# Graph network kernel: SP's node-block transfers stand two steps later in its message-stage program

## The chip, the cores and the metric

The kernel runs on one core of one Trainium2 chip. The metric is the device time of one execution in microseconds, given as the median of several runs. The five engines (PE = TensorE, DVE = VectorE, ACT = ScalarE, POOL = GpSimd, SP = SyncE) each run a program of their own and meet at semaphores; SP computes nothing, it issues transfers.

## The reference, cut to what matters

A graph of 100,000 nodes with 96 features and 25,000 edges passes through four residual layers (`x = x + layer(relu(layernorm(x)))`). The stage that the change touches belongs to the third layer:

```python
node_feat = _mlp(x, W_node, b_node, g_node, beta_node)
edge_feat = _mlp(edge_attr, W_edge, b_edge, g_edge, beta_edge)
row, col = (edge_index[0], edge_index[1])
message = jnp.concatenate([x[row], x[col], edge_feat], axis=1)
message = _mlp(message, W_msg, b_msg, g_msg, beta_msg)
agg = jax.ops.segment_sum(message, col, num_segments=node_feat.shape[0])
return agg + node_feat
```

`_mlp` is a matmul with bias, a relu and a batch norm over all rows. Edges are sorted by their target `col`.

## The kernel before, in words

The work is a row of stages, each a block of engine programs that ends with a barrier. The message stage does two things side by side in 50 steps.

**Edges.** A step takes one group of 500 edges, as 4 tiles of 125 rows. GpSimd gathers the source and target rows of `x2` (8 indirect transfers, `gather_both`, L1378). VectorE normalises them (`stats`, `invert`, `apply`, L255 to L290), with a root taken by ScalarE in between. TensorE transposes and multiplies, ScalarE copies and applies relu, and the sums per target go to `U`. Each group needs three small transfers of SP, all with 125 rows: ROW (L1454), the group's target numbers on every row, which VectorE's `same_target` (L316) compares; E4 (L1457), the 4 edge attributes, which TensorE transposes first (L1560); and keep (L1475), the store of the group's base rows `B` (125 x 384 numbers), which VectorE makes in three instructions (L1647 to L1651) two steps after it has normalised the group.

**Nodes.** The 98 blocks of 1,024 nodes (97 full ones) are treated in 49 pairs, two blocks a step (`blocks`, L1436). For a block SP loads FT (L1467, 96 rows of features) and XN (L1470, 128 rows of `x2`), ScalarE applies the batch norm's affine (`affine_of`, L1487, the instruction at L1494), TensorE turns the rows back (`turn_rows`, L1534), VectorE adds them to XN (`add_rows`, L1608, the instruction at L1617), and SP stores the result (L1462). FT, XN and the store move 384 KB each.

Each engine runs `step(at)` for every group with the lags written out by hand (`at.back(lag)` is the item `lag` steps earlier). `free(eng, sem, at, ring)` waits until the item `ring` places earlier is used up, `landed` and `left` wait for a transfer. Rings of ROW, E4, B, FT and XN have R = 4 slots. All of SP's transfers go into one hardware queue, q1, in program order, and SP stops at a wait with everything behind it. GpSimd's gathers have a queue of their own, q0; both are served by the same 16 DMA engines. ScalarE and TensorE issue no transfers in this stage.

The order that the change touches, before, in SP's step n: ROW and E4 of group n; the stores of pair n-2; FT and XN of pair n, for each block FT, then a wait until the store of the block 4 places earlier has landed, then XN; and keep of group n-4. On the other engines in their step n:

- ScalarE: relu of group n-1, the affine of pair n's first block, the copy of E4's transpose, the root of group n, and later the affine of the second block.
- VectorE: `same_target` of group n, `add_rows` of pair n-1 in four halves spread over the step, `stats`, `invert` and `apply` of group n, and, just ahead of the last half of `add_rows`, the base rows of group n-2.
- GpSimd: the gathers of group n, once the base rows of group n-4 are made.

Of the kernel before, what the change touches and what calls it, by code (L numbers as in the profile page):

```python
# [88 lines left out]
def pipeline(eng, items, depth, step, me=None):  # L89

    head = 2 * R
    tail = max(head, (items - 1) // R * R)
    for i in range(head):
        before = me.n if me else 0
        step(At(i // R, i % R))
    per_turn = R * (me.n - before) if me else 0
    count = me.n if me else 0
    if tail > head:  # L100
        with eng.Fori(head // R, tail // R) as t:
            if me:
                me.base, me.n = per_turn * (t - head // R), count
            for r in range(R):
                step(At(t, r))
    if me:
        me.base, me.n = 0, count + per_turn * (tail - head) // R
    for i in range(tail, items + depth):
        step(At(i // R, i % R))


def ready(eng, sem, at):

    eng.wait_ge(sem, at.n + 1)


def free(eng, sem, at, ring):

    if not (at.fixed and at.n < ring):
        eng.wait_ge(sem, at.n - ring + 1)  # L120
# [7 lines left out]
def left(eng, sems, at, each=16):  # L128

    if not (at.fixed and at.turn == 0):  # L130
        eng.wait_ge(sems[at.slot], each * at.turn)


def build(nc, A, out):
# [28 lines left out]
    with ctx:  # L163
# [74 lines left out]
        def sp_seen(sp):  # L238

            sp.sem_inc(sp_gate, 1)  # L240
# [55 lines left out]
        def is_item(at, items):  # L296
            return not at.fixed or 0 <= at.n < items

        def one_group(groups, g):
            return groups[:, bass.ds(g, 1), :, :].rearrange("p g u k -> p (g u) k")  # L300

        def edge_row(src, g):

            return src.rearrange("(a n) -> a n", a=1)[:, bass.ds(g * GE, GE)].to_broadcast([EP, GE])
# [776 lines left out]
        def shape(at):  # L1081

            return (TAILP, TAILG) if at.fixed and at.n == FULL else (NP, NG)

        def one_block(table, at):
            P, G = shape(at)
            return block_view(table, at.n, P, G)

        def f_block(at, P, G):

            rows = f_table[D * at.n:D * at.n + D, :] if isinstance(at.n, int) else f_table[bass.ds(D * at.n, D), :]
            return rows.rearrange("f (g n) -> f g n", g=NG)[:, 0:G, 0:P]
# [311 lines left out]
        with ExitStack() as c:  # L1404
# [31 lines left out]
            def blocks(at):  # L1436

                pair = [At(2 * at.turn + (2 * at.slot + i) // R, (2 * at.slot + i) % R) for i in range(2)]
                return [b for b in pair if is_item(b, NB)]

            def half_done(b, h):

                return 2 * b.n + h + 1

            with nc.Block() as block:
                @block.sync
                def _(sp):
                    sp.wait_ge(s_one, R + 3)

                    def step(at):  # L1450
                        if is_item(at, GR):
                            free(sp, s_same, at, R)
                            sp_seen(sp)
                            sp.dma_start(ROW[at.slot][:, :], edge_row(A["dst"], at.n)).then_inc(s_row[at.slot], 16)  # L1454
                            free(sp, s_et, at, R)
                            sp_seen(sp)
                            sp.dma_start(E4[at.slot][:, :, 0:4], one_group(e4_groups, at.n)).then_inc(s_e4[at.slot], 16)  # L1457
                        for b in blocks(at.back(2)):
                            P, G = shape(b)
                            sp.wait_ge(s_o, half_done(b, 1))  # L1460
                            sp_seen(sp)
                            sp.dma_start(one_block(out, b), XN[b.slot][0:P, 0:G, :].rearrange("p g f -> p (g f)")).then_inc(s_on[b.slot], 16)  # L1462
                        for b in blocks(at):
                            P, G = shape(b)
                            free(sp, s_fa, b, R)
                            sp_seen(sp)
                            sp.dma_start(FT[b.slot][:, 0:G, 0:P], f_block(b, P, G)).then_inc(s_ft[b.slot], 16)  # L1467
                            left(sp, s_on, b)
                            sp_seen(sp)
                            sp.dma_start(XN[b.slot][0:P, 0:G, :].rearrange("p g f -> p (g f)"), one_block(x2, b)).then_inc(s_xn[b.slot], 16)  # L1470
                        o = at.back(R)
                        if is_item(o, GR):
                            ready(sp, s_b, o)
                            sp_seen(sp)
                            sp.dma_start(one_group(keep_groups, o.n), B[o.slot][:, :, :]).then_inc(s_keep[o.slot], 16)  # L1475
                    pipeline(sp, GR, R, step)
                    for k in range(R):
                        sp.wait_ge(s_keep[k], 16 * ((GR - 1 - k) // R + 1))
                        sp.wait_ge(s_on[k], 16 * ((NB - 1 - k) // R + 1))
# [504 lines left out]
```

## Time and profile before

| | |
|---|---|
| median of 3 runs | 4519.23 us (4516.45 to 4535.53) |
| the profiled execution's own time | 4515.98 us |
| its span | 4513.9 us |
| PE / DVE / ACT / POOL busy, share of the span | 74% / 67% / 27% / 73% |
| message stage | about 2430 to 3140 us of the span |

The profile is one execution. Times within it are in microseconds from the span's start; busy times leave out instructions that only issue transfers. The DMA share is the mean busy share of the core's 16 DMA engines. An idle time is put down to what ended it, the last thing waited for.

### The profile page before, as it was taken

What the parts mean: (1) busy time and instruction counts of PE and PEld (TensorE: products, weight loads), DVE (VectorE), ACT (ScalarE), POOL (GpSimd) and SP (SyncE); (2) the same over time, 40 slices, a digit from 0 to 9 for tenths busy, and PEclk for the clock granted to TensorE, in tenths of its full rate; (3) what the DMA queues carried; (4) which work ended last, traced back from release to release, by engine and by line L of the source; (5) the groups of instructions that cost most, each with busy time, mean ns of one, the idle gap of its engine ahead of it and who ended that gap; (6) DMA issues with size and microseconds to landing.
All of it is one profiled execution on the core that took longest, in us unless ns stands there. A gap on an engine that the chain in (4) does not pass through costs nothing. (4 is left out here: it accounts for less than half of the span.)

```text
span 4513.9 us, 73295 instructions
## 1 busy us (share of the span) xinstructions
PE 3330.5 (74%) x19317; PEld 2710.4 (60%) x19317; DVE 3010.3 (67%) x10661; ACT 1202.6 (27%) x2191; POOL 3282.5 (73%) x2418
## 2 busy tenths in 40 slices
PE   6768888679965388888984888888653587767654
PEld 1466777556765377777773555555653576767653
DVE  8878888656632289999995666665654455555554
ACT  0112222223300034444442444444000344443000
POOL 3788878778668766776765777775787888886687
PEclk9878888767755589999997777777555556666555
DMA  9456655733211155555554888886222333332221
GB/s 325 122 104 117 118 120 116 77 79 76 60 24 27 31 177 185 192 189 191 191 186 125 228 227 227 231 228 179 61 58 47 84 79 79 79 77 54 59 59 46
DMA packets 600954, 556.86 MB, mean 123 GB/s; under 512 B 441520, under 2 KB 488358, under 8 KB 600051
## 3 DMA queue, kind: packets, MB, share of 16 engines
q1 hardware_dynamic: 377425, 383.29, 29.8%
q0 software_dynamic: 198400, 95.15, 12.4%
q10 hardware_dynamic: 24994, 77.00, 5.2%
q14 instruction: 97, 0.79, 0.1%
q8 instruction: 38, 0.62, 0.1%
HBM read 344.50 MB, written 249.89 MB: 132 GB/s over the span
## 5 line engine op out<-in xcount | busy, mean ns | idle before, releaser
L1389 POOL DMA_INDIRECT l_x<-x_table,l_idx x400 | 510.9, 1277 | 208.3 <-issue 111.1
L1389 POOL DMA_INDIRECT l_x<-out_dram,l_idx x400 | 528.2, 1321 | 131.1 <-issue 108.8
L520 POOL DMA_INDIRECT x_table<-l_tot,l_to x200 | 401.1, 2006 | 103.8 <-issue 56.8
L1172 POOL TENSOR_TENSOR n_c<-n_x,n_mean 128x768 f32<-128x768 f32 x196 | 288.0, 1469 | 226.6 <-PE n_pt L1239 140.1
L259 DVE BATCH_NORM_STATS2 l_st<-l_x 125x6 f32<-125x96 f32 x1000 | 174.3, 245 | 355.6 <-DMA l_x<-out_dram,l_idx 229.3
L615 PEld LDWEIGHTS l_plook<-deg_h,l_hot 128*125 128x125 f16 x3200 | 317.0, 152 | 89.2 <-issue 89.0
L615 PE MATMUL l_plook<-deg_h,l_hot 128*125 128x196 f16 x3200 | 325.9, 269 | 38.9 <-DVE l_sq L733 25.6
L502 POOL DMA_INDIRECT l_x<-in_x_dram,dst_i x200 | 250.7, 1253 | 139.1 <-DMA l_x<-in_x_dram,dst_i 75.6
L873 POOL DMA_INDIRECT out_dram<-l3b_o,l3b_idx x200 | 251.6, 1258 | 111.1 <-issue 101.0
L873 POOL DMA_INDIRECT out_dram<-l2b_x,l2b_idx x200 | 251.8, 1259 | 110.0 <-issue 107.2
L873 POOL DMA_INDIRECT agg_table<-l1b_h,l1b_idx x200 | 254.4, 1272 | 91.7 <-issue 59.7
L1175 POOL TENSOR_TENSOR n_c<-n_c,n_rstd 128x768 f32<-128x768 f32 x196 | 288.0, 1469 | 35.3 <-POOL n_c L1172 35.1
L1266 PE MATMUL n_pz<-WsT,n_h 97*128 97x96 f32 x1566 | 304.1, 276 | 3.5 <-ACT n_h L1195 3.5
L1267 PE MATMUL n_pz<-n_ag,ident 128*128 128x96 f32 x1566 | 306.4, 278 | 0.0
L931 POOL DMA_INDIRECT l_x<-x_table,l_idx x200 | 253.3, 1267 | 68.8 <-issue 56.7
L1266 PEld LDWEIGHTS n_pz<-WsT,n_h 97*128 97x128 f32 x1566 | 248.4, 194 | 52.6 <-issue 48.0
L1819 PE MATMUL l_pt<-ident,l_c 125*96 125x125 f32 x400 | 95.0, 418 | 238.7 <-DVE l_c L280 238.7
L284 ACT ACTIVATE l_w<-l_w,eps_col 125x8 f32<-125x8 f32 (+1 forms) x150 | 44.2, 294 | 834.0 <-DVE l_w L269 834.0
L857 PE MATMUL l2b_pcar<-carry,l2b_pick 100*125 100x97 f32 x800 | 183.4, 423 | 111.8 <-DVE l2b_pick L847 111.6
L857 PE MATMUL l3b_pcar<-carry,l3b_pick 100*125 100x104 f32 x800 | 183.5, 423 | 110.8 <-DVE l3b_pick L847 110.8
L857 PE MATMUL l1b_pcar<-carry,l1b_pick 100*125 100x96 f32 x800 | 181.4, 422 | 112.8 <-DVE l1b_pick L847 112.8
L1239 PE MATMUL n_pt<-ident,n_c 128*96 128x128 f32 x1566 | 193.1, 277 | 90.0 <-POOL n_c L1175 90.0
(265 smaller groups left out, 8855.8 us busy)
## 6 DMA issues: line engine op xcount, KB each, us to landing
n_x<-x_table SPq DMA_DIRECT2D x194, 384.0 KB, 3.0
x_table<-in_x_dram SPq DMA_DIRECT2D x16, 2343.8 KB
n_ag<-agg_table SPq DMA_DIRECT2D x97, 384.0 KB, 4.2
x_table<-n_x SPq DMA_DIRECT2D x97, 384.0 KB
f_table<-n_f ACTq DMA_DIRECT2D x97, 384.0 KB
n_ft<-f_table SPq DMA_DIRECT2D x97, 384.0 KB
out_dram<-n_x SPq DMA_DIRECT2D x97, 384.0 KB, 5.9
agg_table<-zeros ACTq DMA_DIRECT2D x48, 768.0 KB, 4.2
```

The source lines that it names most:

```text
L502: pool.indirect_dma_start(X[:, t, :], None, A["x"], bass.IndirectOffsetOnAxis(ap=dst_i[:, t:t + 1], axis=0)).then_inc(s_gat[g % R], 16)
L520: pool.indirect_dma_start(x1, bass.IndirectOffsetOnAxis(ap=to[g % R][:, u:u + 1], axis=0), TOT[g % R][:, u, :], None, compute_op=ALU.add). ...
L615: last = pe.matmul(plook[0:EP, u, k * LH:(k + 1) * LH], H[:, k, j, u * EP:(u + 1) * EP], deg_h[:, s, j, :], start=(j == 0 and s == 0), sto ...
L857: last = pe.matmul(self.pcar[k][:, u * self.w:(u + 1) * self.w], self.pick[k][:, h, u, :], carry[:, h, 0:self.w], start=(h == 0), stop=(h ...
L873: pool.indirect_dma_start(table, bass.IndirectOffsetOnAxis(ap=idx[at.slot][:, u:u + 1], axis=0), rows[at.slot][:, u, :], None, bounds_chec ...
L931: pool.indirect_dma_start(X[at.slot][:, u, :], None, x1, bass.IndirectOffsetOnAxis(ap=idx[at.slot][:, u:u + 1], axis=0)).then_inc(s_gat[at ...
L1172: pool.tensor_tensor(C[k][0:P, 0:G, :], src[at.slot][0:P, 0:G, :], over_row(T.mean, P, a, G), ALU.subtract).then_inc(s_d, 1)
L1175: pool.tensor_tensor(C[k][0:P, 0:G, :], C[k][0:P, 0:G, :], over_row(T.rstd, P, a, G), ALU.mult).then_inc(s_c, 1)
L1239: last = pe.transpose(p[:, g // 4, (g % 4) * P:(g % 4 + 1) * P], C[at.pair()][0:P, g, :], ident[0:P, 0:P])
L1266: pe.matmul(pZ[0:P, g // 4, to], H1[o.pair()][:, g, 0:P], WsT[:, :], start=True, stop=False)
L1267: last = pe.matmul(pZ[0:P, g // 4, to], ident[0:P, 0:P], AG[o.slot][0:P, g, :], start=False, stop=True)
L1389: pool.indirect_dma_start(X[at.slot][:, h * GT + u, :], None, table, bass.IndirectOffsetOnAxis(ap=idx[at.slot][:, h, u:u + 1], axis=0)).th ...
```

## The change

In SP's step n the stores of finished node blocks are now those of pair n-4 (before n-2), and the loads are those of pair n-2 (before n). ROW, E4 and keep stay where they were: groups n, n and n-4. The waits of each transfer stay the same.

```diff
@@ -1455,12 +1455,12 @@
                             free(sp, s_et, at, R)
                             sp_seen(sp)
                             sp.dma_start(E4[at.slot][:, :, 0:4], one_group(e4_groups, at.n)).then_inc(s_e4[at.slot], 16)
-                        for b in blocks(at.back(2)):
+                        for b in blocks(at.back(4)):
                             P, G = shape(b)
                             sp.wait_ge(s_o, half_done(b, 1))
                             sp_seen(sp)
                             sp.dma_start(one_block(out, b), XN[b.slot][0:P, 0:G, :].rearrange("p g f -> p (g f)")).then_inc(s_on[b.slot], 16)
-                        for b in blocks(at):
+                        for b in blocks(at.back(2)):
                             P, G = shape(b)
                             free(sp, s_fa, b, R)
                             sp_seen(sp)
```

## Rows read from the trace of the kernel before

**Rows 1.** Table of stretches, message stage: length, busy times (instructions), PE clock, DMA share, GB/s

```profile
core 0: us, PE busy (x) PEld busy (x) DVE busy (x) ACT busy (x) POOL busy (x), PEclk, DMA share, GB/s
2430.00:3140.00 710.00, 576.43 (x2730) 389.70 (x2731) 457.20 (x1388) 299.24 (x440) 510.90 (x400) 0.74 0.79 221
```

**Rows 2.** Waits from 2370 to 3150: total us, times, longest

```profile
ACT n_fa L1494 <- DMA n_ft<-f_table: 160.9, 48, 14.2
...
DVE l_same L316 <- DMA l_row<-in_dst_dram: 101.6, 43, 4.7
...
DVE l_rstd L289 <- ACT l_w L284: 75.2, 45, 3.2
...
DVE l_st L259 <- DMA l_x<-x_table,l_idx: 33.4, 12, 13.7
```

**Rows 3.** Timeline of SP's issues in one step: start, duration, line, transfer

```profile
2725.21 0.32 SPq L1475 DMA_DIRECT2D keep_rows<-l_base  x1
2725.86 4.21 SPq L1454 DMA_DIRECT2D l_row<-in_dst_dram  x1
2730.32 2.10 SPq L1457 DMA_DIRECT2D l_e<-in_edge_attr_dram  x1
2732.82 2.82 SPq L1462 DMA_DIRECT2D out_dram<-n_x  x2
2735.99 0.36 SPq L1467 DMA_DIRECT2D n_ft<-f_table  x1
```

**Rows 4.** Timeline of the computing engines in that step and the one before it

```profile
2712.08 1.25 ACT L1494 ACTIVATE n_fa<-n_ft,node_ac 96x1024 f32<-96x1024 f32 x1 [3.96 <-DMA n_ft<-f_table]
...
2718.06 0.56 DVE L1651 TENSOR_TENSOR l_base<-l_base,l_x 125x384 f32<-125x384 f32 x1
...
2722.13 0.59 PE L1560 MATMUL l_pe<-ident,l_e 125*5 125x125 f32 x4 [0.69 <-DMA l_e<-in_edge_attr_dram]
...
2726.37 1.24 ACT L1494 ACTIVATE n_fa<-n_ft,node_ac 96x1024 f32<-96x1024 f32 x1 [3.81 <-DMA n_ft<-f_table]
...
2732.50 0.56 DVE L1651 TENSOR_TENSOR l_base<-l_base,l_x 125x384 f32<-125x384 f32 x1
...
2732.98 0.55 DVE L1617 TENSOR_TENSOR n_x<-n_po,n_x 128x384 f32<-128x384 f32 x1
...
2737.21 0.68 DVE L316 TENSOR_TENSOR l_same<-l_row,dst_f 125x500 f32<-125x500 int32 x1 [3.54 <-DMA l_row<-in_dst_dram]
...
2737.43 0.99 PE L1560 MATMUL l_pe<-ident,l_e 125*5 125x125 f32 x4 [1.08 <-DMA l_e<-in_edge_attr_dram]
...
2741.27 1.24 ACT L1494 ACTIVATE n_fa<-n_ft,node_ac 96x1024 f32<-96x1024 f32 x1 [3.88 <-DMA n_ft<-f_table]
```

**Rows 5.** Table of stretches, two single microseconds of that step

```profile
2728.00:2729.00 1.00, 0.87 (x2) 0.24 (x2) 0.58 (x2) 1.00 (x4) 0.69 (x2) 1.00 1.01 243
...
2733.00:2734.00 1.00, 1.00 (x6) 1.00 (x6) 0.67 (x4) 1.00 (x2) 0.01 (x1) 0.50 0.40 137
```

**Rows 6.** Groups of instructions, GpSimd's gathers from 2430 to 3110: busy, mean ns, idle before

```profile
L1389 POOL DMA_INDIRECT l_x<-x_table,l_idx x390 | 498.5, 1278 | 205.2 <-issue 108.1 <-DVE l_base L1651 71.8 <-DVE l_idx L1376 25.4
```

**Rows 7.** Timeline at the stage's start

```profile
2429.67 0.29 SPq L1454 DMA_DIRECT2D l_row<-in_dst_dram  x1
...
2434.66 0.68 DVE L316 TENSOR_TENSOR l_same<-l_row,dst_f 125x500 f32<-125x500 int32 x1 [4.67 <-DMA l_row<-in_dst_dram]
...
2435.77 0.99 PE L1560 MATMUL l_pe<-ident,l_e 125*5 125x125 f32 x4 [10.47 <-DMA l_e<-in_edge_attr_dram]
...
2436.94 1.24 ACT L1494 ACTIVATE n_fa<-n_ft,node_ac 96x1024 f32<-96x1024 f32 x1 [14.15 <-DMA n_ft<-f_table]
```

**Rows 8.** SP's own waits, at the stage's end

```profile
SPq L1478 <- DMA keep_rows<-l_base: 3.0, 1, 3.0
```

**Rows 9.** Table of stretches, single microseconds at the stage's start and end

```profile
2430.00:2431.00 1.00, 0.00 (x0) 0.00 (x0) 0.00 (x0) 0.00 (x0) 0.27 (x1) 0.50 0.12 36
...
3143.00:3144.00 1.00, 1.00 (x12) 1.00 (x11) 0.00 (x0) 0.24 (x1) 0.00 (x0) 1.00 0.45 108
```

## The prediction

> **What bounds the kernel now.** The first view is the table of stretches for the message stage: of 710 us TensorE is busy 576, GpSimd 511, VectorE 457, ScalarE 299, and the DMA engines move data 0.79 of the time [rows 1]. Nothing is full, so a loop of waits sets the pace. The second view, the waits, offers two candidates [rows 2]. VectorE stands 101.6 us, in 43 of the 50 steps, before `same_target` until the row of targets (ROW) has landed. ScalarE stands 160.9 us, 48 times, before the affine of a node block until the block's features (FT) have landed: once for each of the 49 pairs but one. VectorE's third wait, 75.2 us for the root, hangs on the second, since the root stands behind the first affine and the copy of the small attributes in ScalarE's program.
>
> Which of the two closes the loop is read from the timeline of one step [rows 3, 4]. Call T the moment when FT of a pair's first block lands, 2726.37. The affine starts, then come the copy, the root, `invert`, `apply`, an `add_rows` and three instructions of the base rows; the last of these ends at 2732.50 + 0.56 = 2733.06, T + 6.69. The last `add_rows` of that step starts at 2732.98 and SP can then issue the second store of finished nodes; FT of the next pair goes out at 2735.99 and lands at 2741.27, T + 14.90. ROW lands at 2737.21 and VectorE goes on at once, but it needs the root of that step, which needs the FT of 2741.27. So ROW's wait has slack behind it: the reader is to see that FT landing to FT landing is the loop, and that ROW's 3.54 us lie inside it.
>
> What fills T + 9.62 (FT issued) to T + 14.90? ROW was issued at 2725.86 and E4 at 2730.32, and they land only at 2737.21 and 2737.43 (the transpose of E4 starts then). The table of single microseconds shows how: at 2728 the DMA engines are busy 1.01 of the time at 243 GB/s, at 2733 only 0.40 at 137 GB/s, although ROW and E4 are both still under way [rows 5]. The transfers with 125 rows thus use about a third of the 16 engines, and stores and FT, which use all of them, end only when these few engines are through. From E4's landing to FT's are 3.84 us, for two stores and FT.
>
> Here a rule bears on the size. By the Trainium skill, DMA: Bandwidth & Descriptors, section Why a DMA increments its semaphore by 16 and not by 1, a transfer is split over the largest count up to 16 that divides the slowest dimension of both sides, and the lowest-numbered engines are used: 5 engines for 125 rows, always the same. The trace agrees, with 0.40 beside gathers. The price of this is worked out below.
>
> **The change part by part.** *Node stores and loads move two steps later in SP's program.* Their own waits set their moment: FT of pair k+1 stands behind the stores of pair k-1, which wait for the end of VectorE's step k, before and after. So the loop keeps its six transfers and T + 6.69.
>
> *ROW and E4, two instructions a step, go out two steps ahead of their use.* That takes VectorE's 101.6 us of waiting for ROW away, and TensorE's for E4. It is worth nothing by itself: what is late next is the root behind FT, and VectorE's idle time moves there.
>
> *The store of base rows (keep) moves too, relative to the loads.* It still stands at the end of an SP step and four groups back, but the loads before it now belong to pair k = n-2, so it stores base rows of group k-2, which VectorE makes in step k itself, ending at T + 6.69. Before, it was the group of two steps earlier and went out at 2725.21 without waiting [rows 3]. Behind this new wait SP queues keep, ROW, E4, both stores, FT: the whole next round. VectorE's buffer of base rows and GpSimd's gathers don't feel it: a gather waits for base rows four groups old, and GpSimd needs (498.5 + 108.1) / 390 x 8 = 12.4 us a step [rows 6], under either step time; its queue keeps its order. ScalarE issues no DMA in this stage.
>
> *What this costs.* Before, the three transfers with 125 rows use their few engines while the chain of T + 6.69 is computed; that cover is gone. After, none of them starts before T + 6.69 plus some 0.15 for the semaphore, T + 6.84, and stores and FT come behind. Prices from the quiet ends of the stage: ROW alone, issued at 2429.67, is used at 2434.66, 4.99 us later; E4 behind it at 2435.77, 1.1 later [rows 7]. The last keep alone makes SP wait 3.0 us [rows 8], of which about 1.2 pass before bytes move (ROW, issued at 2429.67, has moved little by 2431 [rows 7, 9]); so 1.8 us on the engines. In series: T + 6.84 + 1.8 + 4.99 + 1.1 = T + 14.7 for E4's landing, where it was T + 11.06; the loop grows by 3.7 us. The step before, from 2712.08 to 2726.37, has its base rows at 2718.62 (T + 6.54) and E4 at 2722.13 (T + 10.05) [rows 4]; there E4 would land at T + 14.58, 4.5 later. I take the mean, 4.1 us.
>
> Bounds: if keep hides wholly beside ROW, 1.8 less; if ROW, 125 x 500 numbers of 4 bytes, moves as fast as keep at the end, 250 KB at 108 GB/s = 2.3 us + 1.2 = 3.5 instead of 4.99 [rows 9], 1.5 less; with both, 0.8 us a step. The upper end adds keep's 1.2 in full and nothing else: 5.3 us. I take the series, because the 7.1 us from the end of ROW's issue (2725.86 + 4.21) to its landing in mid-stage show transfers waiting for each other.
>
> By the same page's Specifications an engine moves about 27 GiB/s; as an estimate, keep and ROW (192 and 250 KB) would need 442 KB / 5 engines = 3.0 us together, so 1.2 + 3.0 + 1.1 = 5.3 where the series has 7.9; the step would grow by 1.5 us and the kernel to about 4590.
>
> *Sum.* The first keep goes out with pair 2, the last FT is pair 48's: 46 intervals. 46 x 4.1 = 189 us. At the start FT of pair 0 now stands behind three ROWs and E4s instead of one: some 2 x 5 us later than 2436.94 by the prices above. It is hidden, since VectorE, done with its first instruction at 2435.34, waits 13.7 us for the first gather, to 2449 [rows 2, 7]; without that cover it would cost 10 us, once. The profiled execution took 4515.98, the median is 4519.23, 3.2 above it: 4515.98 + 189 + 3 = 4708, about **4705**.
>
> **The rivals.** *Faster: the ROW wait was the bound.* If keep, ROW and E4 didn't hold up the stores and FT (served beside them rather than ahead), E4 and ROW would drop out of the loop. FT, issued at about T + 10 as now, would land about 3.8 us later, T + 13.8, and the loop would shrink by some 1.1 us or more, down to GpSimd's 12.4: (14.29 was the interval before this one, 1.9 above it): 46 x 1.1 to 46 x 1.9 = 50 to 90 us, 4430 to 4470. For it: ROW's wait is real and in nearly every step. Against it: in [rows 5] few engines work while stores are due, and FT's landing follows E4's by about 4 us in both steps. It decides from the point where E4's landing is earlier than T + 11. The Trainium skill speaks for this one (same page, Rules for kernel authors: issue a DMA early, compute, wait late); the trace agrees that ROW has no slack on VectorE, and disagrees that this wait is the last to end. Chance 0.09.
>
> *No change.* The new wait costs what the queue's order gives back: at the lower bounds together with 0.8 us won by VectorE starting its step early. Within 20 us of 4519. For it: the bytes are the same, and SP's stalls in issuing ROW and E4 (4.21 and 2.10 us [rows 3]) vanish. Against it: those stalls lie in the shade of the chain. Chance 0.07.
>
> *The change not doing what it says* is excluded: ROW does go out two steps ahead, since its own waits are for groups four back.
>
> *Forecast,* slower: 0.84.
>
> **How the numbers follow.** Half a per cent, 23 us, is about what a measurement here can tell from no change. The forecast's own range is 0.8 to 5.3 us in 46 intervals, 4556 to 4763. I give 4565 to 4765: it leaves out the faster rival, the unchanged one and a small rest, about 0.2 together. Slower 0.84, same 0.07, faster 0.09.
>
> **What would show it.** In the changed profile VectorE's wait for ROW should be near nothing, ScalarE's for FT far above 160.9 us (by about 190), and SP should wait for the base rows some 5 to 8 us in nearly every step, where keep now follows its loads at once. The DMA share of the stage should fall to about 0.79 x 710 / 900 = 0.62, and the affines' spacing from about 14 to about 18 us. Step by step: a single microsecond around T + 5 to T + 7 with only gathers moving shows the lost cover; E4's landing between T + 13 and T + 16 shows the price. I am wrong if FT lands no later than T + 15 although keep went out after T + 6.7, or if another wait, the gathers' for instance, ends last.

## The result and the profile after

The changed kernel takes 4699.8 us (median of 4 runs, 4688.12 to 4706.27), the kernel before 4523.39 in the same comparison: ratio 1.0384, 95% interval 1.0351 to 1.0417, slower by 176 us. The forecast was 4705 in 4565 to 4765. One of the ten runs of the first experiment below fell in a slow state of the chip (4771.52 us, at a granted TensorE clock of 0.58); its ratio leaves that run out.

The table of stretches of the changed kernel, message stage (columns as in [rows 1]):

```profile
2430.00:3310.00 880.00, 585.24 (x2710) 409.07 (x2710) 450.38 (x1384) 294.22 (x438) 484.04 (x399) 0.70 0.65 177
```

The same work now takes some 170 us more, and every engine's busy time is about what it was. The DMA share fell from 0.79 to 0.65. TensorE's granted clock, a mean over its two levels of 1.2 and 2.4 GHz, fell from 0.74 to 0.70, with TensorE busy 585 of 880 us in place of 576 of 710; the chain from FT's landing to the base rows, in which TensorE has a part, still takes 6.5 us (below), so the clock is not what costs. The waits of the changed kernel, 2370 to 3350 (total us, times, longest):

```profile
DVE l_rstd L289 <- ACT l_w L284: 354.7, 48, 8.8
ACT n_fa L1494 <- DMA n_ft<-f_table: 350.3, 48, 21.2
POOL l_x L1389 <- DVE l_base L1651: 276.8, 46, 7.4
```

and SP's own, 2430 to 3350:

```profile
SPq L240 <- DVE l_base L1651: 366.1, 50, 10.9
```

Against [rows 2], VectorE's wait for ROW is down from 101.6 to 4.4 us (one wait, at the start), its wait for the root has grown from 75.2 to 354.7, and ScalarE's wait for FT from 160.9 to 350.3, by 189. SP stands 366 us, 7.3 a step, waiting for the base rows that keep stores. GpSimd waits for the same base rows, 276.8 us, which it had room for.

One step in the changed kernel's timeline, SP's issues and the instructions that answer to [rows 3, 4]:

```profile
2704.37 1.24 ACT L1494 ACTIVATE n_fa<-n_ft,node_ac 96x1024 f32<-96x1024 f32 x1 [6.75 <-DMA n_ft<-f_table]
...
2710.35 0.56 DVE L1651 TENSOR_TENSOR l_base<-l_base,l_x 125x384 f32<-125x384 f32 x1
...
2711.25 0.32 SPq L1475 DMA_DIRECT2D keep_rows<-l_base  x1
...
2711.91 0.38 SPq L1454 DMA_DIRECT2D l_row<-in_dst_dram  x1
2712.05 0.68 DVE L316 TENSOR_TENSOR l_same<-l_row,dst_f 125x500 f32<-125x500 int32 x1 [0.52 <-PE l_pu L1593]
2712.54 0.28 SPq L1457 DMA_DIRECT2D l_e<-in_edge_attr_dram  x1
...
2713.10 3.70 SPq L1462 DMA_DIRECT2D out_dram<-n_x  x2
...
2717.17 0.41 SPq L1467 DMA_DIRECT2D n_ft<-f_table  x1
...
2722.15 1.24 ACT L1494 ACTIVATE n_fa<-n_ft,node_ac 96x1024 f32<-96x1024 f32 x1 [6.83 <-DMA n_ft<-f_table]
```

With T = 2704.37, the base rows end at 2710.91 (T + 6.5), keep goes out at T + 6.9, FT only at T + 12.8, since the two stores need 3.70 us to be issued, and FT lands at T + 17.8. `same_target` starts without a wait for ROW. The table of single microseconds shows what the DMA engines do meanwhile:

```profile
2707.00:2708.00 1.00, 1.00 (x2) 0.00 (x0) 0.96 (x2) 0.20 (x1) 0.00 (x0) 0.50 1.03 250
2708.00:2709.00 1.00, 0.11 (x1) 0.00 (x0) 0.79 (x2) 0.00 (x0) 0.00 (x0) 0.50 0.55 136
2709.00:2710.00 1.00, 0.68 (x4) 0.69 (x5) 0.97 (x3) 0.00 (x0) 0.00 (x0) 0.50 0.03 7
2710.00:2711.00 1.00, 1.00 (x7) 1.00 (x6) 0.96 (x3) 0.74 (x1) 0.00 (x0) 0.50 0.00 0
2711.00:2712.00 1.00, 1.00 (x7) 1.00 (x7) 0.52 (x3) 0.97 (x2) 0.15 (x1) 0.50 0.00 0
2712.00:2713.00 1.00, 1.00 (x8) 0.98 (x7) 0.95 (x2) 0.50 (x1) 1.00 (x1) 0.50 0.29 78
2713.00:2714.00 1.00, 1.00 (x6) 0.90 (x5) 1.00 (x7) 0.00 (x0) 0.69 (x2) 0.50 0.25 43
```

They are full until T + 3.6 and busy half of the next microsecond, then do next to nothing for three (0.03, 0.00, 0.00), and then work at a share of 0.25 to 0.29, the worth of 4 to 5 of the 16 engines. GpSimd's gathers, which I had expected to run through the gap, stand still in it, because they wait for the same base rows.

### The profile page after: what moved, and what is told of

Its sections match the earlier page's. It is cut to its first block and busy times, and to the rows that moved or that the text cites. A ratio compares the mean times of both kernels' runs of the same rounds, so it can differ in the third digit from the quotient of the medians.

```text
span 4686.0 us, 73295 instructions
## 1 busy us (share of the span) xinstructions
PE 3340.3 (71%) x19317; PEld 2731.7 (58%) x19317; DVE 3004.2 (64%) x10661; ACT 1199.5 (26%) x2191; POOL 3257.2 (70%) x2418
## 5 line engine op out<-in xcount | busy, mean ns | idle before, releaser
L1389 POOL DMA_INDIRECT l_x<-x_table,l_idx x400 | 486.3, 1216 | 409.6 <-DVE l_base L1651 276.8
L931 POOL DMA_INDIRECT l_x<-x_table,l_idx x200 | 252.4, 1262 | 68.9 <-issue 56.7
L289 DVE RECIPROCAL l_rstd<-l_w 125x8 f32<-125x8 f32 (+1 forms) x150 | 28.8, 192 | 373.7 <-ACT l_w L284 373.7
```

What stands on the lines that cost most here:

```text
L931: pool.indirect_dma_start(X[at.slot][:, u, :], None, x1, bass.IndirectOffsetOnAxis(ap=idx[at.slot][:, u:u + 1], axis=0)).then_inc(s_gat[at ...
L1389: pool.indirect_dma_start(X[at.slot][:, h * GT + u, :], None, table, bass.IndirectOffsetOnAxis(ap=idx[at.slot][:, h, u:u + 1], axis=0)).th ...
```

## The experiments

Each ratio is to the kernel before, run beside it; it is worked out from the single runs and differs a little from the quotient of the medians. The theories: A, the added wait of keep holds up everything behind it in SP's queue, and its price is keep, ROW and E4 in series on few DMA engines; the others are named where they are used.

**Keep two steps later as well** (on the changed kernel):

```diff
-                        o = at.back(R)
+                        o = at.back(R + 2)
                         if is_item(o, GR):
                             ready(sp, s_b, o)
...
-                    pipeline(sp, GR, R, step)
+                    pipeline(sp, GR, R + 2, step)
```

> The changed kernel with keep also two steps later (base rows of group n-6 instead of n-4), so that keep stands behind the same loads as in the kernel before and needs no wait, while ROW and E4 stay two steps early. Theory A (the added wait on the base rows holds up keep, ROW, E4 and with them the stores and FT): the loop falls back to the one before, 14.2 us a step, ratio 0.99 to 1.005, about 4520; SP's wait for base rows near zero, VectorE's wait for ROW near zero too, its time gone to the root. Rival B (moving the node transfers behind the small loads is what costs): stays at 1.03 or more, above 4660. Rival C (ROW's wait was worth its 100 us and keep's wait hid the gain): 0.98 to 0.985, 4430 to 4460.

Measured: 4520.56 us, ratio 0.9992 (0.9971 to 1.0013). The loss is gone, and SP's wait for base rows with it (6.2 us in place of 366.1). Its waits, 2370 to 3340:

```profile
ACT n_fa L1494 <- DMA n_ft<-f_table: 161.2, 45, 21.4
...
DVE l_rstd L289 <- ACT l_w L284: 126.7, 46, 4.8
...
DVE l_st L259 <- DMA l_x<-x_table,l_idx: 70.9, 42, 14.0
...
DVE l_same L316 <- DMA l_row<-in_dst_dram: 4.3, 1, 4.3
```

This is also what the change was aimed at, without its side effect: ROW's wait falls from 101.6 to 4.3 us, and nothing is won. VectorE waits the same time elsewhere: 51 more for the root, 38 more for gathered rows. Rivals B and C fall.

**Keep's wait alone** (on the kernel before, `o = at.back(R)` of keep made `o = at.back(2)`).

> The kernel before with one edit: keep stores the base rows of group n-2 instead of n-4, so that SP meets the added wait, while ROW and E4 keep their old place one step ahead. Theory A: the wait alone gives the whole cost, ratio 1.03 to 1.045, 4660 to 4730, SP waiting 6 to 8 us a step for base rows; ROW now lands after VectorE wants it, by some 7 us, but still ahead of FT. Rival B (the order of loads costs, not the wait): 1.00, about 4523. Rival D (ROW's early issue saves something that the change's time already contains): above 1.05, over 4750.

Measured: 4728.86 us, ratio 1.0477 (1.0435 to 1.0519), just above A's range and at the lower edge of rival D's. The wait alone gives all of the loss and a little more: ROW and E4, now late, cost 0.9% that their early issue saves in the changed kernel: to that extent rival D holds. As they are waited for here, this run shows their landing, which the changed kernel hides. Its timeline:

```profile
2701.43 0.56 DVE L1651 TENSOR_TENSOR l_base<-l_base,l_x 125x384 f32<-125x384 f32 x1
...
2702.22 0.32 SPq L1475 DMA_DIRECT2D keep_rows<-l_base  x1
2702.80 0.45 SPq L1454 DMA_DIRECT2D l_row<-in_dst_dram  x1
...
2708.86 0.68 DVE L316 TENSOR_TENSOR l_same<-l_row,dst_f 125x500 f32<-125x500 int32 x1 [6.25 <-DMA l_row<-in_dst_dram]
2709.91 0.51 PEld L1560 LDWEIGHTS l_pe<-ident,l_e 125*5 125x5 f32 x4 [6.24 <-DMA l_e<-in_edge_attr_dram]
...
2713.08 1.24 ACT L1494 ACTIVATE n_fa<-n_ft,node_ac 96x1024 f32<-96x1024 f32 x1 [8.12 <-DMA n_ft<-f_table]
```

From the base rows' end, 2701.99, to E4's landing are 7.92 us, where the prediction's series had 0.15 + 1.8 + 4.99 + 1.1 = 8.0; from there to FT 3.2.

**Keep one step later** (on the changed kernel, `at.back(R + 1)` and `pipeline(sp, GR, R + 1, step)`).

> The changed kernel with keep one step later only (base rows of group n-5). VectorE makes those in its step k-1, which has ended when the loads of pair k are issued, so the wait is met. Theory A (it is the wait, and it decides at exactly one step): ratio 0.995 to 1.005, as with keep two steps later (0.999); SP's wait for base rows near zero. Rival G (the cost falls gradually with the distance, through queueing): 1.01 to 1.025.

Measured: 4527.83 us, ratio 1.0003 (0.9987 to 1.0020). One step decides, and no queueing is left over: base rows of group n-4 are waited for, those of n-5 are there (SP waits 7.4 us for base rows in the whole stage).

**ROW on 128 rows** (on the changed kernel, and on the kernel before; the 3 more rows are loaded and not used):

```diff
-            ROW = [sb(f"l2_row{k}", [EP, GE], I32, c) for k in range(R)]
+            ROW = [sb(f"l2_row{k}", [NP, GE], I32, c) for k in range(R)]
...
-                            sp.dma_start(ROW[at.slot][:, :], edge_row(A["dst"], at.n)).then_inc(s_row[at.slot], 16)
+                            sp.dma_start(ROW[at.slot][:, :], A["dst"].rearrange("(a n) -> a n", a=1)[:, bass.ds(at.n * GE, GE)].to_broadcast([NP, GE])).then_inc(s_row[at.slot], 16)
...
-                            same_target(v, S[at.slot], ROW[at.slot], at.n).then_inc(s_same, 1)
+                            same_target(v, S[at.slot], ROW[at.slot][0:EP, :], at.n).then_inc(s_same, 1)
```

> The changed kernel with ROW loaded on 128 rows instead of 125 (the 3 more rows are not used). Theory A with few engines as the price: ROW, about 2.5 to 3.8 us of the 17.8 us loop, spreads over all engines and costs about 1; 46 x 1.5 to 2.8 = 70 to 130 us less, ratio 1.01 to 1.025, 4570 to 4630. Rival E (the loop is set by SP's issue of the two stores, 3.7 us, and by bytes, not by the few engines): within 20 us of the change, 1.035 or more.

> The kernel before with ROW loaded on 128 rows instead of 125. Theory A: ROW leaves the few engines that hold up stores and FT, the loop shrinks from 14.2 towards the gathers' 12.4 us; 46 x 1 to 1.8 = 45 to 85 us less, ratio 0.98 to 0.99, 4440 to 4480. Rival E (bytes or the chain of 7 us and the issue set the loop): 0.995 to 1.005. VectorE's wait for ROW should fall well below 100 us in either case.

Measured: the change with it 4670.85 us, 1.0335 (1.0296 to 1.0375); the kernel before with it 4477.39 us, 0.9909 (0.9880 to 0.9938). The first lies in neither range, nearer to rival E: ROW's spreading wins about 0.5% there. The second is faster than before, just short of A's range. What matters is the pair: with ROW on all engines, the change costs 4670.85 - 4477.39 = 193 us, no less than the 176 with ROW on few. By A the price should have shrunk with ROW.

**All three spread** (ROW as above; keep and E4 each as two transfers, in both kernels):

```diff
+                            for p0, p1 in ((0, 112), (112, EP)):
+                                sp.dma_start(E4[at.slot][p0:p1, :, 0:4], one_group(e4_groups, at.n)[p0:p1]).then_inc(s_e4[at.slot], 16)
...
+                            for p0, p1 in ((0, 112), (112, EP)):
+                                sp.dma_start(one_group(keep_groups, o.n)[p0:p1], B[o.slot][p0:p1, :, :]).then_inc(s_keep[o.slot], 16)
```

> The kernel before with all three 125-row transfers spread over more DMA engines: ROW on 128 rows, keep and E4 each as two transfers of 112 and 13 rows (two more issues a step). It is the partner of the next run. If the few engines still held the step up after ROW's spreading (0.991): 0.975 to 0.985, 4410 to 4460. If the DMA engines are simply full by then (0.91 of the time busy with ROW spread): 0.985 to 0.995.

> The change on top of that kernel. Theory A as predicted (the growth is keep, ROW and E4 in series on a few engines after the wait): spread, they cost 1 to 1.5 us a step more than under cover, so 45 to 70 us over its partner. Theory I (the growth is the idle time of the DMA engines between the end of the pair's loads and keep, whatever the shape of the transfers): 3.3 to 3.9 us a step, 150 to 185 us over its partner.

Measured: 4477.78 us, 0.9890 (0.9844 to 0.9936), for the kernel before, and 4656.43 us, 1.0284 (1.0249 to 1.0320), for the change: 179 us over its partner. A's price on few engines would have been 45 to 70; the loss lies in theory I's range. The timeline of the spread change shows the few engines gone and the loss still there:

```profile
2701.64 1.24 ACT L1496 ACTIVATE n_fa<-n_ft,node_ac 96x1024 f32<-96x1024 f32 x1 [7.08 <-DMA n_ft<-f_table]
...
2708.42 0.93 SPq L1477 DMA_DIRECT2D keep_rows<-l_base  x2
...
2711.43 1.02 SPq L1463 DMA_DIRECT2D out_dram<-n_x  x2
...
2712.83 0.37 SPq L1468 DMA_DIRECT2D n_ft<-f_table  x1
...
2718.05 1.24 ACT L1496 ACTIVATE n_fa<-n_ft,node_ac 96x1024 f32<-96x1024 f32 x1 [5.46 <-DMA n_ft<-f_table]
```

The two stores now need 1.02 us to be issued instead of 3.70, FT goes out at T + 11.2, and still lands at T + 16.4: 3.1 us after the 13.3 us step that this kernel has without the change.

**FT ahead of the stores** (on the changed kernel, on the kernel before, and there with ROW on 128 rows; the loop over a pair's blocks is cut in two):

```diff
+                        for b in blocks(at.back(2)):
+                            P, G = shape(b)
+                            free(sp, s_fa, b, R)
+                            sp_seen(sp)
+                            sp.dma_start(FT[b.slot][:, 0:G, 0:P], f_block(b, P, G)).then_inc(s_ft[b.slot], 16)
                         for b in blocks(at.back(4)):
```

> The changed kernel with each pair's two FT loads issued ahead of the stores of two pairs earlier (FT does not need the stores, XN still does). The added wait of keep stays, and so does the idle time of the DMA engines behind it; only the stores leave the stretch between T + 6.9 and FT's landing. Theory A (FT landing to FT landing is the loop): FT lands 2.5 to 3.5 us earlier, the step falls from 17.7 to about 14.5 to 15.2 us, ratio 1.00 to 1.015, 4520 to 4590. Rival H (the bytes behind the idle stretch set the step, whichever comes first): 1.03 to 1.04.

> The kernel before with each pair's FT loads issued ahead of the stores. Theory A (the FT loop alone sets 14.2 us): FT no longer waits for the end of the step, the loop opens and the gathers' 12.4 us or VectorE's wait for ROW come next: ratio 0.98 to 0.99, 4440 to 4480. Rival F (the few DMA engines that serve 125 rows are busy all of the 14.2 us, so the order of loads changes nothing): 0.995 to 1.005.

> The kernel before with FT ahead of the stores and ROW loaded on 128 rows. Theory A: the step comes down to the gathers' 12.4 to 12.8 us, ratio 0.975 to 0.985, 4410 to 4460. Rival F: as ROW on 128 rows alone, 0.991. VectorE's waits for ROW and for the root both fall; its wait for the gathered rows becomes the largest.

Measured: on the change 4652.56 us, 1.0278 (1.0255 to 1.0300); on the kernel before 4579.46 us, 1.0120 (1.0093 to 1.0148), slower; with ROW on 128 rows 4519.53 us, 0.9981 (0.9964 to 0.9997). Theory A missed all three times, and F and H, the rivals, were not met exactly either. FT's landing is not a bound by itself. The waits of the kernel before with FT first, 2370 to 3340:

```profile
DVE l_same L316 <- DMA l_row<-in_dst_dram: 158.5, 41, 7.8
...
ACT n_fa L1496 <- DMA n_ft<-f_table: 31.6, 8, 14.4
```

and SP's, 2430 to 3340:

```profile
SPq L240 <- DMA out_dram<-n_x: 258.1, 93, 5.9
```

FT's wait is down to 31.6 us from 160.9, and SP now waits 258.1 us, 83.2 before, for the stores to land before it may load XN (two FT loads stand before them); keep, ROW and E4 come later, and VectorE waits for ROW.

**Without the added wait, and with ROW spread.** The last two runs are the candidates for a kernel that beats both: keep two steps later with ROW on 128 rows, and the same with keep and E4 split too.

> ROW and E4 two steps early, keep two steps later (no added wait), ROW on 128 rows. Theory I: the early issue gains nothing while DMA engines set the pace: 0.988 to 0.994, as ROW on 128 rows alone (0.991). If VectorE's remaining wait for ROW (42 us there) counts once the DMA engines are relieved: 0.98 to 0.986.

> The same with keep and E4 split as well: the version most likely to beat both kernels. Theory I: as its partner without the early issue, within 0.3%. If the waits for ROW count: 0.3 to 1% better than that.

Measured: 4478.81 us, 0.9893 (0.9863 to 0.9923), and 4480.56 us, 0.9888 (0.9850 to 0.9926). Both beat the kernel before by 1.1%, and ROW on 128 rows alone does by 0.9%; within the intervals the early issue of ROW and E4 and the split of the two others add nothing to it.

## Why the prediction was right, and where it was not

A table over the pairs puts the runs together. The step is the distance of the first and the last of the 98 affines, two a step, over 48.5; the DMA share is that of the table of stretches from 2500 to 3000; idle is (1 - share) x step. An estimate, as the two are not taken over quite the same stretch.

| kernel | step us | DMA share | idle us a step |
|---|---|---|---|
| before | 14.2 | 0.81 | 2.7 |
| changed | 17.7 | 0.66 | 6.0 |
| ROW on 128 rows, before / changed | 13.3 / 17.2 | 0.91 / 0.72 | 1.2 / 4.8 |
| all spread, before / changed | 13.3 / 17.0 | 0.89 / 0.72 | 1.5 / 4.8 |
| before, keep's wait alone | 18.4 | 0.63 | 6.8 |
| changed, keep two later | 14.1 | 0.83 | 2.4 |
| before, FT first | 15.5 | 0.72 | 4.3 |

In the three pairs the change adds 3.5, 3.8 and 3.6 us to the step and 3.3, 3.6 and 3.3 us to the idle time of the DMA engines. Their busy time stays at 11 to 12.5 us a step in all rows, so that their idle time must grow with the step, whatever the cause. What says more is how it lies: of the 500 single microseconds from 2500 to 3000 none has a DMA share below 0.1 in the kernel before and 76 have in the changed one; with ROW on 128 rows it is 0 and 79, with all spread 13 and 79. That is 2.7, 2.7 and 2.3 us more of a step with hardly any transfer.

The timelines of the same stretch show where in the step the time goes (medians, which need not add up to the mean step). From FT's landing to the end of the base rows it is 6.5 to 6.6 us in all six kernels of the pairs. From FT's issue to its landing it is 5.4 us before and 5.3 after (4.9 and 6.1 with ROW on 128 rows, 4.8 and 5.9 with all spread). From the end of the base rows to FT's issue, in which SP now issues keep, ROW, E4 and both stores, it grows from 2.1 us to 5.9, and in the other pairs from 1.4 to 4.9 and from 1.4 to 4.8. The order of issue alone is not the price, though: with FT first on the changed kernel FT is issued 2.1 us after the base rows again, and then takes 8.4 us to land.

- *The added wait of keep, and what is queued behind it:* right, and shown from both sides. With the wait removed the loss is gone (0.9992), with the wait alone it is there (1.0477), and it turns on one step (1.0003). SP's wait is 7.3 us a step, forecast 5 to 8.
- *ROW's early issue is worth nothing by itself:* right (0.9992 with ROW's wait at 4.3 us). With the added wait in place it does save 0.9%, which the prediction did not have. The rule of the Trainium skill that was weighed there (DMA: Bandwidth & Descriptors, Rules for kernel authors, issue early and wait late) gains nothing here: the trace shows that the wait which went was not the last to end.
- *The size:* 4.1 us a step forecast, 3.5 measured as a mean over the stage ((3299.8 - 2440.7) / 48.5 against (3126.6 - 2436.9) / 48.5, the first and last affines). Over the 46 intervals that the forecast counts, from the first affine of pair 2 to that of pair 48, it is 3.7 ((3293.93 - 2470.91) / 46 against (3120.91 - 2469.70) / 46): 172 us, where 189 were forecast, and the two profiled executions differ by 172 as well. That the median lies only 5 us below the forecast is in part luck: the sum of 4708 was rounded down, and the profiled execution of the changed kernel, 4688.12, is the fastest of its four, 12 us below their median. Two smaller terms: the first affine does come later, by 7 us counted from the first ROW's issue, and this is hidden as forecast, for VectorE starts its statistics 19.3 us after that issue in both kernels. And the 0.15 us for the semaphore stands in no row; from the end of the base rows to keep's issue it is 0.24 us in the changed kernel (median).
- *What makes the size:* here a step failed. "Prices from the quiet ends of the stage", keep, ROW and E4 in series on few engines, gives the right landing time (8.0 us forecast; with keep's wait alone 7.92 in the step shown and 7.6 in the median; the other estimate, 5.3, is too low), but is not the cause of the growth: with the three spread the change costs 179 us, as before. What grows instead is the time from the base rows to FT's issue, 3.4 to 3.8 us in all three pairs, with 2.3 to 2.7 us of hardly any transfer from the end of the pair's loads to keep. The lower bounds of the forecast, made by taking ROW and keep cheaper, were drawn at the wrong term.
- *FT landing to FT landing is the loop:* too narrow. That loop passes through SP's queue and the DMA engines, and taking the stores out of it moves the waiting to XN and ROW instead (1.012). FT is where the queue's lateness is seen first.
- *GpSimd's gathers do not feel it:* right for the end, wrong in a detail: they wait 276.8 us for the same base rows (71.8 before), and none of them runs in the idle stretch shown.
- *The few engines* are real: with ROW on 128 rows the DMA share rises from 0.81 to 0.91 and the kernel gains 0.9%. The rule of the Trainium skill on how a transfer is split (DMA: Bandwidth & Descriptors, section Why a DMA increments its semaphore by 16 and not by 1) agrees with this. Splitting keep and E4 as well gained no more (0.9890).

Not settled is what the 5.2 us from FT's issue to its landing consist of in the changed kernel with everything spread (2712.83 to 2718.05), although the stores before it have been issued. It is no more than the 5.4 us of the kernel before, and the DMA engines are busy 0.88 to 1.19 of each microsecond from 2713 to 2718; no run took stores or gathers away. Nor is it settled why FT lands so late behind its issue when it goes first.

## What to carry to other kernels

When a group of transfers is moved in a queue written in program order, look at what stays in place: here the store that was not moved met, two steps later, a wait that had always been fulfilled. In the three pairs the wait on the issuing engine cost about the same, whatever the shape of the transfers, and most of it is seen as microseconds with a DMA share near zero; so count them. They are not the whole measure: with FT first on the changed kernel only 14 of 500 are left of the 76, and yet 2.8% of the 3.8% remain lost. And a large wait of an engine, 101.6 us here, is worth something only if no other wait on the way ends later.

## What the runs showed of the hardware

- Three rows more than needed made a transfer cheaper: ROW on 128 instead of 125 rows moves 2.4% more bytes and takes 0.9% off the whole kernel.
- Issuing a transfer took SP 0.3 us on an idle queue, but up to 4.21 us for ROW [rows 3] and 3.70 us for two stores behind the 125-row transfers; with those spread, two stores of the changed kernel took 1.02 us. Here a long issue was the sign of a backlog.
